# Other places for five of the closing gather groups, and scatters over 12 half phases beside a scan

**Profile.** One profiled execution on the slowest core, in us unless ns is written; L12 is line 12 of the kernel. 1 busy time (PEld: TensorE's weight loads), 2 busy tenths in 40 slices (PEclk: granted clock), 3 DMA queues, 4 the chain that ended last, 5 costly groups with the idle time before them and its releaser, 6 DMA issues.

```text
span 1232.7 us, 19349 instructions
## 1 busy us (share of the span) xinstructions
PE 994.9 (81%) x5509; PEld 748.2 (61%) x5509; DVE 870.1 (71%) x2958; ACT 718.6 (58%) x2042; POOL 591.8 (48%) x660
## 2 busy tenths in 40 slices
PE   3677689857999987779996669798899997788883
PEld 2455468745676744457773338677678776577872
DVE  2676766667789899859989977577777677566321
ACT  2887787667778776667875325455455544342220
POOL 3200230017154566845357787745584657856242
PEclk9955669966899977689998579899999999799996
DMA  9500047403254200045330036437566564465882
GB/s 256 153 0 1 13 150 216 141 16 109 83 160 127 70 11 18 27 133 175 109 92 15 20 112 207 146 117 220 180 189 193 168 193 137 156 206 178 261 273 89
DMA packets 109722, 157.87 MB, mean 128 GB/s; under 512 B 10064, under 2 KB 79696, under 8 KB 109488
## 3 DMA queue, kind: packets, MB, share of 16 engines
q1 hardware_dynamic: 96736, 136.34, 35.9%
q0 software_dynamic: 8528, 18.19, 4.8%
q10 hardware_dynamic: 4352, 2.10, 0.6%
HBM read 129.52 MB, written 31.26 MB: 130 GB/s over the span
## 4 chain that ended last, share of the span: by engine, by line
PE 45%; DVE 22%; ACT 10%; issue 9%; POOL 8%; DMA 5%; SPq 1%; POOLq 0%; DVEq 0%; ACTq 0%
PE h_bank L1504 11%; PE h_bank L1513 10%; PE sc_bank L1418 7%; ACT sc_bank L803 5%; PE mix_bank L1336 5%; PE sc_bank L1358 3%; DVE Pw L1060 3%; DVE nmx_b L1004 3%; DVE rings L1071 3%; ACT qk L794 3%; POOL xg L708 3%; POOL gbuf L721 2%; DVE qk L991 2%; POOL rings L651 2%; DMA wring<-wcat 2%
## 5 line engine op out<-in xcount | busy, mean ns | idle before, releaser
L651 POOL TENSOR_TENSOR rings<-Rs_b,Abc 128x512 f32<-128x512 f32 x128 | 162.9, 1274 | 225.6 <-DVE Pw L1060 224.6
L803 ACT ACTIVATE sc_bank<-sc_bank,nmx_b 128x256 f32<-128x256 f32 x512 | 228.1, 449 | 45.4 <-DVE nmx_b L1004 44.4
L875 ACT ACTIVATE hid<-h_bank 128x512 f32<-128x512 f32 x191 | 112.5, 597 | 200.6 <-PE h_bank L1504 200.4
L1504 PEld LDWEIGHTS h_bank<-xT,wring 128*128 128x128 f32 x1528 | 194.5, 203 | 42.6 <-DVE xT L1188 21.3
L1504 PE MATMUL h_bank<-xT,wring 128*128 128x128 f32 x1528 | 208.4, 291 | 12.9 <-DVE xT L1188 7.2
L1513 PE MATMUL h_bank<-wring,hid 128*128 128x128 f32 x1528 | 198.6, 284 | 15.0 <-ACT hid L875 15.0
L1513 PEld LDWEIGHTS h_bank<-wring,hid 128*128 128x128 f32 x1528 | 186.3, 197 | 19.4 <-ACT hid L875 17.0
L1004 DVE TENSOR_REDUCE nmx_b<-sc_bank 128x2 f32<-128x512 f32 x256 | 171.2, 683 | 23.4 <-PE sc_bank L1358 23.1
L1197 DVE COPY eos<-h_bank 128x128 f32<-128x128 f32 x191 | 53.0, 288 | 180.6 <-PE h_bank L1513 174.7
L1358 PE MATMUL sc_bank<-qk 24*128 24x256 f32 x512 | 112.4, 405 | 72.3 <-ACT sc_bank L803 56.5
L1060 DVE SCALAR_TENSOR_TENSOR Pw<-rings,bc_b,du_b 128x128 f32<-128x128 f32 x512 | 169.0, 392 | 2.5 <-ACT rings L848 2.2
(11 more groups left out here) (174 smaller groups left out, 1463.5 us busy)
## 6 DMA issues: line engine op xcount, KB each, us to landing
wring<-wcat SPq DMA_DIRECT2D x191, 512.0 KB, 4.4
stage<-xg SPq DMA_DIRECT2D x41, 256.0 KB, 5.9
yg<-eos SPq DMA_DIRECT2D x41, 256.0 KB, 5.6
wcat<-in_w SPq DMA_DIRECT2D x16, 256.0 KB, 5.4
xg<-stage SPq DMA_DIRECT2D x2, 1536.0 KB, 11.7
X<-in_x SPq DMA_DIRECT2D x16, 128.0 KB, 4.9
xg<-xnb,pos POOLq DMA_INDIRECT x128
gbuf<-yg,pos POOLq DMA_INDIRECT x128, 2.7
```

The lines of the kernel that those rows point to most:

```text
L651: pool.tensor_tensor(exp_slot(k).rearrange("p (n d) -> p n d", d=D), Rs[:, c].unsqueeze(1).broadcast_to([P, 4, D]), Abc[:, s].rearrange("p ...
L803: last = act.activation(s[:, c * L:(c + 1) * L], s[:, c * L:(c + 1) * L], ACT.Exp, bias=nmx_b[:, b % 2, c, r:r + 1], accum_out=Z_b[:, b % ...
L1504: last = pe.matmul(hb[b % 2][:, f], wring[:, n % WR, 0, f], xT[:, b % 2], start=True, stop=True)
```

**Starting point.**

- median of 3 executions: 1230.38 us (1222.23 to 1230.49)
- the profiled execution: 1234.47 us, its span 1232.7 us
- PE busy: 994.9 us, 81% of the span
- DVE busy: 870.1 us, 71%
- ACT busy: 718.6 us, 58%
- POOL busy: 591.8 us, 48%
- mean granted TensorE clock: 0.855 of full
- scatters (L708): 128, 127.8 us busy
- gathers (L721): 128, 124.9 us busy

**Reference program.**

```python
x = x + attn_a(layernorm(x), ...)   # 16 heads of 8, softmax over keys
x = x + ffn(layernorm(x), ...)      # 8 experts, each token takes its top 2
x = x + attn_b(layernorm(x), ...)   # selective scan, 16 states
x = x + ffn(layernorm(x), ...)
```

**Patch.** The entries of `FINAL` for sequences 0 to 9 get other places; those for 10 to 15 stay. And where a phase with scatters has a scan in its main part (phases 13, 17, 18, 21 and 24), the scatters go over its halves 0 to 11 and not over all 16.

```diff
-        FINAL = [(23, 4, (0, 1)), (24, 4, (2, 3)), (25, 0, (4, 5)), (25, 5, (6, 7)), (25, 10, (8, 9)), (27, 1, (10, 11)), (27, 8, (12,)),
-                 (27, 12, (13, 14)), (28, 6, (15,))]
+        FINAL = [(23, 0, (0, 1)), (23, 6, (2, 3)), (23, 12, (4, 5)), (25, 2, (6, 7)), (25, 9, (8, 9)), (27, 1, (10, 11)), (27, 8, (12,)), (27, 12, (13, 14)), (28, 6, (15,))]
...
                     for ly, g in scatter_of(n):
                         total = slots_of(ly, g)
-                        spread = HALVES if cm is not None else 1
+                        spread = 12 if cm is not None else 1
                         for m in range(half * total // spread, min((half + 1) * total // spread, total)):
                             scatter_rows(ly, g, m)
```

**Effect.** The kernel now needs 1.3% less time.

| | before | after |
|---|---|---|
| median of 10 executions each | 1230.43 us (1222.23 to 1237.76) | 1214.98 us (1209.16 to 1219.42) |
| the profiled execution's span | 1232.7 us | 1217.0 us |
| mean granted TensorE clock | 0.855 | 0.876 |

The ratio after to before is 0.9874, with an interval of 0.9849 to 0.9899: 1.3% or 15.5 us faster, inside the predicted range (1190 to 1219), with 10.6 us less of a gain than the 26 forecast.

A forecast was written before the change was run, and what follows sets the result against it. No engine was held always busy, PE nearest, with POOL's late exponents, gathers and scatters holding up ScalarE and PE. Terms (a) to (g) summed to -26.1 us, taking the median from 1230.4 to 1204 us, range 1190 to 1219.

The forecast's parts named there:

- (a): Start of run (1, 2), after phase 13: scatters end sooner, PE's wait for stage goes, early scatters cost zero; -4.6 us.
- (b): Start of run (1, 3), after phase 17: PE's waits go, -6.4 us, less 2.4 not given back; -4.0 us.
- The slower rival: POOL bounds each pair that gets an indirect DMA, no pair losing one shortens; +24 us, 1254 us, chance 0.05.
- (c): Phases 18 and 21: no stage load is waited for, more scatters early, fewer late; 0, -3 to +3 us each.
- (d): Phase 23 gets 24 gathers in place of 8, excess mostly going into later idle time; +4 us, bounds 0 and +8.
- (e): Phase 24 loses 8 gathers, the 6.76 us wait for the fold goes, late pairs give 2.2; -9.0 us.
- (f): Start of run (2, 2): scatters of phase 24 end four halves earlier, PE's wait for stage goes; -6.0 us.
- (g): Phase 25 loses 8 gathers, the 10.03 us gather wait and a multiplication at the lower clock go; -6.5 us.
- The first gather of phase 23: Rival at (23, 0): the gather waits for run (2, 0)'s last store; a few us, 1208 us, counted within forecast's 0.70.
- no change: Rival: phase 23 costs its full 8 us, early scatters 12, phases 24 and 25 gain little; 1226 us, chance 0.13.
- More than forecast: Rival: phase 23 hides all its added gathers and other terms reach far bounds; -38 us, 1192 us, chance 0.12.
- The sign that was named for being wrong: Over the whole kernel, the forecast is wrong if ScalarE's 82.4 us wait for exponents does not fall.

The follow-up runs named there:

- the kernel with four buffers: The changed kernel with four buffers in place of two for the gathered rows of the second expert layer: 1206.42 us, ratio 0.9823.
- the kernel with all that helped: The changed kernel with closing gathers at (23, 4), (23, 12), (25, 2), (25, 9), (26, 5), four gather buffers, phase 17's scatters over 14 halves: 1199.08 us, ratio 0.9769.

**Why the prediction was right, and where it was off.**

- **(a), the start of run (1, 2)**: -5.0 for -4.6, and the agreement is luck. The prediction took the early scatters at zero and the wait at 4.6 us; in fact phase 13 grew by 4.8 us and phase 14 fell by 11.2. Over the ten kernels that share the code of phases 13 to 16 with the change, this stretch gained from 4.7 to 9.2 us (they differ in phases 14 and 15), and 0.4 in the one that keeps the scatters over 16. Why phase 14 gives back more than its wait is open.
- **(b), the start of run (1, 3)**: this step failed, +3.2 for -4.0, and makes 7.2 of the 10.4 us between forecast and trace. The prediction said that of the 5.1 us shifted into the early pairs 2.4 are not given back, and that the waits of 5.46 and 0.92 us are then saved in full. Both terms were wrong. Phase 17, from P7 to P7, grew by 4.8 of the 5.1 us (48.0 to 52.7), for the exponent of the last chunk is behind all 16 scatters now and the route's exp behind it; phases 18 and 19 together got 1.6 back. And the wait for `stage` was covered for the most part: it ended only 2.1 us behind P7, and its absence is worth about 1.5 us in phase 18. Over 14 halves it is gone (0.2 us), over 16 it is there (5.4 to 5.9), and both take the same time over phases 17 to 19, 143.7 to 145.1 us. PE had the wait, but P of the scan set the pace. The slower rival named this mechanism for four phases. Its first half, the early scatters on the path, holds in phases 13 and 17 (+4.8 each) and 18 (+6.5) and not in 21; its second half, that no later pair gets shorter, comes near in phase 17 alone, for phases 14 and 19 gave 11.2 and 8.1 us back.
- **(c)**: step (c), with phase 21, is -1.9 for 0 and within its bounds, but so is chance: the kernel with `FINAL` alone, whose code up to there is that of before, has -4.0. Phase 18 grew and phase 19 fell by more; where phase 17 is left at 16 halves the three come out at 0.0 to -1.3, so zero for phase 18 was about right.
- **(d), 16 gathers more in phase 23**: +5.6 for +4, within 0 to 8. Wrong was the manner. The prediction held the waits for combines to be VectorE's own half and harmless, with none over 4 us; one took 6.74 us, and another, in phase 25, 4.51. That wait did no harm in phase 23 (the kernel with four buffers), but the work did. The prediction let half of the excess run into the idle time of the next phase, and less of it could.
- **(e) and (f)**: -4.4 and -9.1 for -9.0 and -6.0, together -13.6 for -15. The late pairs of phase 24 were to give 2.2 us in (e); what GpSimd saves there shows at the opening of phase 25, whose stage loads now go out at 1053.0 us, 6 us ahead of P7 of phase 24. The 6.76 us wait for the fold did go (the longest in phase 24 is 0.23), but gathers of sequences 4 and 5 still ran until 1020 us and took some of the same place; with four buffers (e) is -7.5 and (f) -7.6.
- **(g)**: -5.6 for -6.5. The 10.03 us wait at the gather and the multiplication at TensorE's lower clock level are gone. The kernel with the spread alone shows the cause from the other side: with the old gathers, phase 25 gives 5.2 us of an earlier start back.
- **The first gather of phase 23** waited for no store, as it was forecast: it went out at 961.36 us with no idle time before it. **The combine of sequences 4 and 5** at (24, 2), which by the page "SBUF — State Buffer" of the Trainium skill, section "Who interferes with whom", was to cost 3 us more, took 2.43 us for its eight instructions: GpSimd was issuing scatters beside it and computing nothing. Two instructions of another combine, beside an exponent and a fold, took 2.62 us. These rows agree with the rule; its place was elsewhere.

The other rivals: no change (1226) is out by the interval. More than forecast (1192) is out for this change, but the kernel with all that helped gets near it, with another `FINAL`.

The sign that was named for being wrong, ScalarE's wait for exponents not falling, came true almost: 79.9 for 82.4. It was a good sign, for it points at what GpSimd still held up, in phases 17 and 23. The second sign, that phases 13, 17 and 21 grow by the early scatters, came true in 13 and 17 (4.8 us each). Only in 17 was it a loss, so a phase's length says little until the next one is read with it.

**What to carry to other kernels.**

A wait that is plain to see on the busiest engine is worth its length only if nothing else ends near the same place: before it is priced, look for what that engine would wait for next (here P of the scan) and how far behind it the wait ends: 9.2 and 5.4 us behind, two starts of a run gave much, and 2.1 us behind, the third gave 1.5. Indirect DMAs cost their issue time in the queue of the engine that issues them; in phase 23 the first eight added were free and the next eight cost 4 to 6 of their 10.2 us, so count the work of a stage against its length before looking at any wait in it. Mark stages by an engine that sets the pace, never by one that runs ahead or behind.

**What was not expected of the hardware.**

A group of four P instructions of VectorE (128x128, fp32, two inputs from SBUF) takes 1.13 us by itself and up to 3.08 us in phase 23 beside GpSimd's tensor work (4.62 in phase 18). Rows of after in phase 23, VectorE and what GpSimd does beside it, first tensor work and then an indirect DMA:

```profile
997.48 3.08 DVE L1059 SCALAR_TENSOR_TENSOR Pw<-rings,bc_b,du_b 128x128 f32<-128x128 f32 x4
997.75 1.28 POOL L650 TENSOR_TENSOR rings<-Rs_b,Abc 128x512 f32<-128x512 f32 x1
...
1008.13 1.13 DVE L1059 SCALAR_TENSOR_TENSOR Pw<-rings,bc_b,du_b 128x128 f32<-128x128 f32 x4
...
1008.12 0.94 POOL L720 DMA_INDIRECT gbuf<-yg,pos  x1 [0.30 <-issue]
```

This agrees with what the Trainium skill, page "SBUF — State Buffer", section "Who interferes with whom", says of a VectorE instruction with two SBUF inputs. In the windows of step (d) these instructions are busy for 9.0 us before, 13.8 after and 10.4 with four buffers, while phase 23 is 56.5 us long in both of the last two: the 3.3 us between them cost nothing there. The indirect DMAs didn't slow it: in the 40 groups of the trace of after that had only these beside them, the group took 1.11 to 1.16 us.

Traces of the same code differ by up to 4.5 us over phases 13 to 16 (gains of 4.7 to 9.2) and by 5.5 us in what lies ahead of it (P7 of 12 ends between 469.6 and 475.1 us in the twelve traces). From phase 17 to 25 the steps of the changed kernel, taken twice, and of the one with phase 17 over 16, taken twice, repeat within 2 us, but their tails differ by 3.1 and 4.4 us, and step (c) differs by 4.0 us between before and the kernel with `FINAL` alone. A single pair of traces can't price a change of that size there.
